# Other times and places for the late modulation slices, the packed pieces, the broadcast rows and the gating of w_out

**Profiler page.** The page is one execution under the profiler, slowest core; times in us unless marked ns, Lnnn a source line. Parts: engine busy times, 40 slices in busy tenths (PEclk is TensorE's granted clock), DMA queues, the critical chain, the costliest instruction groups (busy, mean ns, idle before and its releaser), DMA issues.

```text
span 328.0 us, 6067 instructions; the slowest of 8 cores (311.3 to 328.0 us)
## 1 busy us (share of the span) xinstructions
PE 268.6 (82%) x2312; PEld 179.5 (55%) x2312; DVE 224.4 (68%) x492; ACT 160.6 (49%) x338; POOL 107.4 (33%) x103
## 2 busy tenths in 40 slices
PE   5778998880999999999988553297986989699992
PEld 3656897550756665555544222054653558477781
DVE  3799934842468887697884310997996987677754
ACT  4465875360411571311174224064985763687764
POOL 1055324030300042033133005555634540378770
PEclk9979999995699999999999759577999799989999
DMA  7999796889712755146844597413324310000001
GB/s 184 307 320 316 194 235 205 167 66 250 200 31 92 202 153 146 36 132 165 211 110 17 59 136 212 130 39 97 92 62 101 90 36 1 2 0 0 3 0 64
DMA packets 30486, 39.88 MB, mean 122 GB/s; under 512 B 3957, under 2 KB 19189, under 8 KB 30454
## 3 DMA queue, kind: packets, MB, share of 16 engines
q1 hardware_dynamic: 26328, 32.13, 39.5%
q10 hardware_dynamic: 4130, 7.37, 9.4%
HBM read 34.25 MB, written 5.25 MB: 120 GB/s over the span
## 4 chain that ended last, share of the span: by engine, by line
PE 33%; DMA 22%; DVE 19%; POOL 8%; issue 8%; SPq 6%; ACT 4%; POOLq 0%; ACTq 0%; DVEq 0%
PE bank L1230 10%; DMA mod_late<-in_wmod 8%; PE bank L1213 7%; DMA packed_sb<-in_packed_gu 6%; PE bank L1248 5%; POOL gsum L560 4%; DVE prob L1049 4%; DMA w_stage<-in_w_qkv 3%; DMA down_scale_sb<-in_down_scales 3%; SPq L442 3%; DVE packed_sb L954 2%; PE bank L1331 2%; DVE packed_sb L951 2%; PE bank L1199 2%; PE bank L1358 2%
## 5 line engine op out<-in xcount | busy, mean ns | idle before, releaser
L734 ACT ACTIVATE prob<-bank 128x512 f32<-128x512 f32 (+7 forms) x128 | 44.1, 413 | 38.1 <-PE bank L1308 37.4
L1308 PE MATMUL bank<-q_st,k_st 100*128 100x256 f16 (+7 forms) x256 | 30.5, 243 | 12.0 <-issue 7.7
L1049 DVE TENSOR_TENSOR prob<-prob,prob_cap 128x64 f32<-128x64 f32 x64 | 26.6, 455 | 18.9 <-ACT prob L734 18.9
L929 DVE TENSOR_REDUCE max_part<-bank 128x1 f32<-128x512 f32 x48 | 30.8, 684 | 12.1 <-PE bank L1248 11.9
L477 POOL TENSOR_TENSOR w_gu_sb<-packed_sb,unit 128x704 f16<-128x704 f16 x16 | 22.7, 1419 | 49.3 <-DVE packed_sb L954 47.0
L1331 PE MATMUL bank<-prob,v 128*32 128x256 f32 (+15 forms) x512 | 24.8, 313 | 16.8 <-DVE prob L1049 15.9
L1248 PE MATMUL bank<-k_st,q_st 96*64 96x512 f16 x160 | 28.2, 411 | 9.5 <-DVE max_part L929 9.2
L650 ACT COPY v<-bank 128x512 f32<-128x512 f32 x16 | 9.4, 587 | 46.8 <-PE bank L1230 46.8
L1308 PEld LDWEIGHTS bank<-q_st,k_st 100*128 100x128 f16 x256 | 16.8, 102 | 27.1 <-issue 13.9
L644 ACT ACTIVATE parts<-bank,bias_col 128x512 f16<-128x512 f32 (+1 forms) x20 | 12.9, 644 | 30.3 <-PE bank L1213 28.1
L516 POOL TENSOR_TENSOR ha_lo<-ht,ha_hi 128x512 fp32r<-128x512 f32 x10 | 13.7, 1381 | 36.8 <-ACT ha_hi L635 36.7
(11 more groups left out here) (155 smaller groups left out, 645.2 us busy)
## 6 DMA issues: line engine op xcount, KB each, us to landing
k_st<-k_parts SPq DMA_DIRECT2D x48, 128.0 KB, 3.0
packed_sb<-in_packed_gu SPq DMA_DIRECT2D x16, 352.0 KB, 5.0
mod_late<-in_wmod ACTq DMA_DIRECT2D x4, 1024.0 KB, 12.8
k_parts<-parts SPq DMA_DIRECT2D x16, 256.0 KB, 4.0
xs<-in_x ACTq DMA_DIRECT2D x3, 1024.0 KB, 12.4
packed_sb<-in_packed_dn SPq DMA_DIRECT2D x11, 256.0 KB, 2.7
w_stage<-in_w_qkv SPq DMA_DIRECT2D x2, 1024.0 KB, 15.7
mod_first<-in_wmod SPq DMA_DIRECT2D x3, 512.0 KB, 9.4
```

What stands on the lines that cost most here:

```text
L734: nc.scalar.activation(prob[:, u % SLOTS, j, :, a:R], sc_ps[i % SB_BANKS][:, :].rearrange("p (k r) -> p k r", k=2)[:, :, 0:R - a], ACT.Exp ...
L929: nc.vector.reduce_max(out, ps[:, :], X).then_inc(mx_free, 1)
L1049: nc.vector.tensor_tensor(blk, blk, cap, ALU.min).then_inc(prob_cut, 1)
L1308: last = nc.tensor.matmul(sc_ps[i % SB_BANKS][:, b * R:b * R + R - a], k_st[0:STACK, h, kt * P:(kt + 1) * P], q_st[0:STACK, h, a:R], start ...
```

**Old kernel.**

| | before |
|---|---|
| time, median of 3 runs | 327.47 us (326.48 to 328.36) |
| profiled execution, slowest core's span | 328.0 us; the other cores 311.3 to 326.1 us |
| busy share PE, DVE, ACT, POOL | 82%, 68%, 49%, 33% |
| chain that ended last | PE 33%, DMA 22%, DVE 19%; DMA of mod_late 8%, of packed_sb 6% |
| 133 to 150 us | PE busy 17.00 of 17 us, DMA share 0.34 |
| 165 to 188 us | PE busy 17.67 of 23 us, granted clock 0.90, 46 GB/s |
| 188 to 210 us | PE busy 7.56 of 22 us, granted clock 0.66, DMA share 0.73 |
| 210 to 240 us | PE busy 25.69 of 30 us, granted clock 0.82 |

**Computes.**

```python
mod = (silu(c) @ wmod).reshape(1, 6, 1, 512)       # c [1, 512], wmod [512, 3072]
sa, ca, ga, sb, cb, gb = (mod[:, i] for i in range(6))
ga = (2 * (ga >= 0) - 1) * maximum(abs(ga), 0.25)  # gb likewise
h = layernorm(x) * (1 + ca) + sa                   # x [1, 2048, 512]
q, k, v = split(h @ w_qkv + b_qkv, 3)              # 16 heads of 32
y = causal_softmax(q @ k.T / sqrt(32)) @ v
x = x + ga * (y @ w_out + b_out)
h = layernorm(x) * (1 + cb) + sb
gate, up = split(h @ dequant_fp4(gate_up_packed, gate_up_scales).T, 2)   # 2 x 1408 columns
y = (silu(gate) * up) @ dequant_fp4(down_packed, down_scales).T
x = x + gb * y / sqrt(mean(y * y) + 1e-6)
```

**Modification.** The four late slices of wmod are asked for and summed later: one in each of chunks 1 and 2 and two in chunk 3 (it was one in each of chunks 0 to 3), and four maxima move from chunk 3 to chunk 4. The write of the gates and the broadcast of b_out are asked for ahead of chunk 4's parts, and w_out between them. In attention the first remaining packed piece is asked for at once, and the gate rows, x1 and the first scales between the following ones. The gating of w_out and its split into high and low parts come six and four steps later, and the wait of VectorE for the gate rows stands at step 24 instead of step 8.

```diff
-    UNITS_IN = {2: EARLY[:H + HG], 3: EARLY[H + HG:H + HG + 26], 4: EARLY[H + HG + 26:]}
+    UNITS_IN = {2: EARLY[:H + HG], 3: EARLY[H + HG:H + HG + 22], 4: EARLY[H + HG + 22:]}
...
-    GATE_OUT_AT = range(PAIRS_K - KT, PAIRS_K)
-    HIGH_OUT_AT = range(PAIRS_K + 1, 2 * PAIRS_K + 1, 2)
-    LOW_OUT_AT = range(PAIRS_K + 3, 2 * PAIRS_K + 3, 2)
+    GATE_OUT_AT = range(PAIRS_K + 2, PAIRS_K + 2 + KT)
+    HIGH_OUT_AT = range(PAIRS_K + 5, 2 * PAIRS_K + 5, 2)
+    LOW_OUT_AT = range(PAIRS_K + 7, 2 * PAIRS_K + 7, 2)
...
-    LATE_AT = {(0, KT + 2): 0, (OWN, KT - 2): 1, (2, KT): 2, (3, KT): 3}
+    LATE_AT = {(OWN, KT - 2): 0, (2, KT): 1, (3, 2): 2, (3, KT + 2): 3}
...
                     for n in range(RING):
                         load_piece(n)
+                    sp.dma_start(io["gate_row"].rearrange("g (f p) -> p g f", p=P), gates[:, :, :],
+                                 allow_slow_non_contiguous=True).then_inc(gate_out, 16)
+                    sp.dma_start(gab[:, :], io["b_out"].partition_broadcast(P)).then_inc(b_loaded, 16)
                 for n in range(KT):
                     stack(e, n)
+                    if e == NE - 1 and n == 1:
+                        sp.wait_ge(tp_done, NE * KT)
+                        sp.dma_start(wo_stage[:, :, :], io["w_out"].rearrange("k p d -> p k d")).then_inc(wo_loaded, 16)
                     if n:
                         unstack(e, n - 1)
...
-            sp.dma_start(io["gate_row"].rearrange("g (f p) -> p g f", p=P), gates[:, :, :],
-                         allow_slow_non_contiguous=True).then_inc(gate_out, 16)
-
-            sp.wait_ge(tp_done, NE * KT)
-            sp.dma_start(wo_stage[:, :, :], io["w_out"].rearrange("k p d -> p k d")).then_inc(wo_loaded, 16)
-            for n in range(NG):
-                sp.wait_ge(parts_out[n], 16 * NE)
-            sp.dma_start(x1[:, :, :], io["xq"].rearrange("(t p) d -> p t d", p=P)).then_inc(x1_loaded, 16)
-            sp.wait_ge(gate_out, 16)
-            sp.dma_start(gate_rows[:, :, :].rearrange("p g d -> p (g d)"),
-                         io["gate_row"].rearrange("g d -> (g d)").partition_broadcast(P)).then_inc(gates_loaded, 16)
-            sp.dma_start(gab[:, :], io["b_out"].partition_broadcast(P)).then_inc(b_loaded, 16)
-
             sp.wait_ge(v_ready, ST)
-            load_scale(0)
-            load_scale(1)
             for n in range(NEARLY + RING, NPIECE):
                 load_piece(n)
+                if n == NEARLY + RING:
+                    for k in range(NG):
+                        sp.wait_ge(parts_out[k], 16 * NE)
+                    sp.wait_ge(gate_out, 16)
+                    sp.dma_start(gate_rows[:, :, :].rearrange("p g d -> p (g d)"),
+                                 io["gate_row"].rearrange("g d -> (g d)").partition_broadcast(P)).then_inc(gates_loaded, 16)
+                if n == NEARLY + RING + 2:
+                    sp.dma_start(x1[:, :, :], io["xq"].rearrange("(t p) d -> p t d", p=P)).then_inc(x1_loaded, 16)
+                if n == NEARLY + RING + 4:
+                    load_scale(0)
+                    load_scale(1)
...
-            load_late(0)
...
                         if n == 0:
-                            load_late(1)
+                            load_late(0)
...
                     if (e, n) == (2, 1):
-                        load_late(2)
+                        load_late(1)
...
                     if (e, n) == (3, 0):
-                        load_late(3)
+                        load_late(2)
...
                     copy_values(e, n)
+                    if (e, n) == (3, 0):
+                        load_late(3)
...
+                if u == GAB_AT:
                     dve.wait_ge(gates_loaded, 16)
                     nc.vector.tensor_scalar(gate_rows[:, 1, :], gate_rows[:, 1, :], F16_SHIFT, None, ALU.mult).then_inc(gate_scaled, 1)
-                if u == GAB_AT:
                     dve.wait_ge(b_loaded, 16)
```

**Effect.** New time over old: 1.0214, so slower.

The changed kernel took 334.15 us (median of 5 runs, 333.01 to 334.61) against 326.79 us before (324.24 to 328.36), a ratio of 1.0214 with a 95% interval of 1.0141 to 1.0286: 7.4 us slower. The forecast of 316 us had the wrong sign. The profiled execution of the changed kernel spans 331.2 us on its slowest core, 318.8 to 331.2 us over all eight.

What follows compares the result with a forecast made beforehand. The prediction took attention to be held by its packed weights, requested late. 10.15 + 3.7 - 1 - 1.5 = 11.4 us, and 327.5 - 11.4 = 316 us, range 308 to 325.

Steps and rivals of the forecast that it cites:

- Asking earlier: Attention: requesting the first remaining packed piece near 166 us instead of 188.00 us removes waits; net gain of all terms 11.4 us.
- 1 us given back: Deduction from the gain: bytes do not shrink, so pieces queued behind the b_out broadcast cost 1 us.
- The step that failed: Gate write and b_out rows move to a time when the DMA is a third busy; 1 us charged for queued pieces.
- The reading of the queue: Attention: SyncE asks for pieces in program order behind five other transfers; the b_out request alone sits 8.22 us.
- 10.15 us for the piece: Attention: VectorE's idle time until 204.72 us, waiting to decode the first late-requested packed piece; all 10.15 us should go.
- TensorE's unexplained gap of 7.4 us: Attention: a TensorE gap that no engine explains, amid the same crowd of transfers; half counted as gain, 3.7 us.
- The two old waits: Projections: VectorE's waits for late slices, 3.23 us and 9.91 us, both expected to stay.
- The slices of chunk 3, charged with 1.5 us: Projections: the slice now summed at chunk 3's third step is requested only about 8 us earlier; cost 1.5 us.
- The danger that the prediction named: Chunk 3's slice lands in 17.87 us, VectorE stalls some 10 us, pieces' ring opens late: 329 us; slower had chance 0.06.
- the four maxima: Projections: four maxima move between chunks where TensorE is full; no cost was charged.

**Why the prediction was wrong.**

The prediction held that attention waited for packed weights because SyncE asked for them behind five other transfers. Asking earlier was to bring 11 us, with 1 us given back for pieces queued behind the broadcast of b_out, since the gate write and that broadcast would stand in chunk 4, where the DMA was a third busy. The kernel became 7.4 us slower instead.

**The main cause.** The write of the gates goes out as 1024 neighbouring pieces of 4 bytes on each of eight cores, and while these writes are under way the transfers of all cores crawl: a jam. Written as 128 runs of 32 bytes with nothing else altered, it lets the changed kernel take 313.05 us and the old one 312.73 us, 4 to 5% less than the kernel before. The jam cost 16.3 us of attention in the kernel before (99.9 against 83.6 us) and costs 16.0 us of chunk 4 in the changed one (52.0 against 36.0 us). The change carried it from one place to the other and did not shrink it. With everything else as in the changed kernel, the same write costs only 7 to 9 us when it falls in attention (92.7 against 83.5 us over all cores, 91.4 against 84.0 us on cores 0 to 3). So its place in chunk 4 is 7 to 9 us dearer, about the 7.4 us lost.

**The step that failed** was that the gate write and b_out could go into chunk 4 for 1 us, because the DMA share there was 0.34 from 133 to 150 us. They cost 16.0 us. Free DMA time was no measure of what a 4 KB transfer would do: from 140 to 160 us the slowest core then ran at a share of 1.03 and 65 GB/s, the first write of chunk 4's parts took 27.9 us to land, and the last maxima of chunk 4 need those parts. With the gate write alone put back, and w_out and b_out left ahead of chunk 4, the kernel took 324.55 us, 0.9973 of the time before, instead of 1.0214. So the place of the gate write is worth 2.4%, more than the whole loss of 2.1%. The broadcast of b_out is the smaller part and acts only within the jam: with it alone put back behind chunk 4, chunk 4 still took 48.8 us and the kernel 1.0093 of the time before, and with the gate write widened it stays ahead and chunk 4 lasts 36.0 us.

**The reading of the queue failed with it.** It was said that the pieces were late because they were asked for late. With the old order and the gate write in 32-byte runs, VectorE no longer waits for a piece in attention, the b_out request takes 0.43 us instead of 8.22 us, and attention lasts 83.6 us, as it does with the new order (83.5 us). The new order is worth nothing once the jam is gone. It is worth 7 us only while the jam sits in attention (91.4 against 98.4 us on the same four cores). The 8.22 us of that request and the 10.9 us from the gate write to the request of the gate rows (5.2 us with 32-byte runs) were the marks of the jam; they were read as the work of a crowd. The reading also rested on one core: on cores 0 and 3 of the kernel before VectorE waited for no piece at all, and attention took 94.5 and 101.9 us there too.

**Right in the outcome, not by its reason: the waits in attention went.** The forecast counted 10.15 us for the piece and 3.7 us of TensorE's unexplained gap of 7.4 us. Attention became 17.0 us shorter, and both waits were gone, because the jam had left attention and not because the pieces were asked for earlier: with the new order and the gate write back in attention, VectorE waits there for pieces for up to 8.5 us on a core and TensorE has a gap of 10.8 us on one. Most of the gap belonged to the jam: as a mean of the eight cores it falls from 6.2 to 1.5 us when only the gate write of the old kernel is widened. What TensorE waited for in it was not tested. The packet records of the kernel before suggest that it was its own instructions: on five of the six cores with a gap of over 4 us, a packet of 16 KB of an instruction queue lands 1.0 to 1.4 us before TensorE goes on.

**Right in part: the late slices.** The two old waits stayed, 4.06 and 9.65 us on the slowest core against 3.23 and 9.91 us. The slices of chunk 3, charged with 1.5 us, brought 1.10 and 4.88 us of new waits there, and the waits for slices over all cores grew from 10.3 to 17.7 us on average. The danger that the prediction named, a landing of 17.87 us for the slice of chunk 3 and a stall of 10 us, did not come: it landed in 7.6 us. Chunk 4 began 3.2 us later in this pair of executions, but that is not shown to be an effect of the change: over five profiled executions with the new slices and orders it began at 130.0 to 132.9 us on average, and with the old ones at 129.7 and, with the gate write widened, at 131.6 us.

**Missed: the four maxima.** They were taken as free since TensorE is full in both chunks. Just because it is full, four more maxima make chunk 4 longer, from 32.8 us on most cores to 36.0 us, with or without the rest of the change: TensorE spends 9.5 us on maxima there instead of 7.4 us, and small waits, mostly for VectorE, add 1.0 us. An earlier start of chunk 4 in return is not to be seen, while the waits for slices grew. So about 3 of the 7 us that the new order saves in attention are lost again in the run with the gate write put back. Its time, 0.9973 of the time before, leaves some microseconds unaccounted for; they aren't settled, since the run with the slices and maxima alone was too unsteady.

The Trainium skill, "DMA: Bandwidth & Descriptors", section "Specifications", says that transfers below 512 bytes are done as read-modify-write. The measurements bear on this only in part: 1024 pieces of 4 bytes that lie 512 bytes apart cost no visible time, so small size alone did not slow this kernel; no run shows how the memory carries out such a write. The same page, section "Anatomy of one DMA — SWDGE (gpsimd) path", says of transfers issued by GpSimd that completion waits for the last write to be confirmed, and that this can take surprisingly long where HBM is the target. This gate write is issued by SyncE, and its trace fits: the landing came 24.7 us after the request, of which the first part was waiting for its turn, but it still came some 10 us after half of its packets, of 9 ns each, had begun. With the pieces 512 bytes apart that was some 3 us.

**What to carry to other kernels.**

Look for the smallest pieces first, whatever their bytes: here a DMA that writes single neighbouring elements from every core held up all others, and its own line in the profile showed nothing but a long landing. When DMA engines are fully busy at a fraction of their usual rate (here 65 GB/s at a share of 1.03, against 222 GB/s at 0.83), the transfers in flight may be the victims; find what slows them before reordering them. Read a wait on several cores before you name its cause. A hidden cost that is moved into a stage whose next step needs its data can be dearer there (16 us against 7 to 9 us), and work moved onto a full engine is paid for.

**What the runs showed of the hardware.**

- 1024 writes of 4 bytes to neighbouring addresses, on each of eight cores, cost 7 to 16 us of the stage they fall in. As 128 runs of 32 bytes they land in 5.4 us and let chunk 4 last 36.0 us instead of 52.0, and 1024 writes of 4 bytes that stand 512 bytes apart, over 512 KB, leave it at 36.0 us as well (landed in 6.6 us). What in the memory holds the close ones up is not shown, nor whether one core alone would do it.
- The damage seems to reach other cores: core 5 needed 2783 ns on average for packets of 2816 bytes, later 143 ns, before its own 4-byte packets began. With the write widened on all cores the slowness is gone; it was not tried on some cores alone.
- The small packets look innocent in the trace at 9 ns each. The time shows up on the transfers around them: rows of b_out, which took 84 ns on core 5, took 1704 to 4337 ns on the slowest core from 153 to 162 us. A gap of TensorE that the profile puts down to no engine shrank with the jam, from 6.2 to 1.5 us as the mean of eight cores in attention.
